# Scores that wait for single tiles of queries and keys in a two-layer decoder

**Profiler page.** One profiled execution on the slowest core, in us unless ns is written; L12 is line 12 of the kernel. 1 busy time (PEld: TensorE's weight loads), 2 busy tenths in 40 slices (PEclk: granted clock), 3 DMA queues, 4 the chain that ended last, 5 costly groups with the idle time before them and its releaser, 6 DMA issues.

```text
span 775.2 us, 25974 instructions
## 1 busy us (share of the span) xinstructions
PE 735.0 (95%) x11323; PEld 576.0 (74%) x11340; DVE 577.9 (75%) x1279; ACT 302.1 (39%) x561; POOL 126.0 (16%) x332
## 2 busy tenths in 40 slices
...
DMA packets 14688, 27.82 MB, mean 36 GB/s; under 512 B 3568, under 2 KB 8944, under 8 KB 14448
## 3 DMA queue, kind: packets, MB, share of 16 engines
...
## 4 chain that ended last, share of the span: by engine, by line
PE 82%; DVE 8%; ACT 4%; DMA 3%; issue 2%; POOL 1%; SPq 1%; POOLq 0%; ACTq 0%; DVEq 0%
PE psum L829 18%; PE psum L822 11%; PE psum L1070 11%; PE psum L947 8%; PE psum L898 4%; PE psum L864 4%; PE psum L856 4%; PE psum L962 3%; ACT pb L529 3%; PE psum L843 3%; PE psum L885 3%; PE psum L815 3%; DVE pb L778 2%; DVE nm L634 2%; PE psum L876 2%
## 5 line engine op out<-in xcount | busy, mean ns | idle before, releaser
L634 DVE TENSOR_REDUCE nm<-psum 128x8 f32<-128x1024 f32 (+1 forms) x160 | 188.4, 1212 | 26.7 <-PE psum L843 20.6
L467 POOL TENSOR_SCALAR st<-st 128x1 f32<-128x1 f32 x112 | 21.7, 194 | 605.2 <-DVE st L643 603.7
L1070 PEld LDWEIGHTS psum<-xt,w_gu 128*128 128x128 f32 x704 | 80.0, 192 | 5.9 <-issue 5.7
L1070 PE MATMUL psum<-xt,w_gu 128*128 128x128 f32 x704 | 83.0, 277 | 0.2 <-DVE nm L634 0.2
L529 ACT ACTIVATE pb<-psum,small 128x1024 f32<-128x1024 f32 x64 | 68.8, 1111 | 29.8 <-PE psum L843 16.6
L529 ACT ACTIVATE pb<-psum 128x1024 f32<-128x1024 f32 x64 | 62.1, 1022 | 38.8 <-PE psum L889 38.3
L469 POOL TENSOR_TENSOR st<-st,small 128x1 f32<-128x1 f32 x112 | 62.2, 556 | 9.3
L669 DVE STREAM_TRANSPOSE kz<-psum 128x512 f32<-128x512 f32 x48 | 34.1, 711 | 28.1 <-PE psum L962 17.7
L650 DVE TENSOR_SCALAR xs<-yb,st 128x256 f32<-128x256 f32 x64 | 30.6, 478 | 29.2 <-POOL st L469 28.7
L947 PE MATMUL psum<-pb,v 128*32 128x128 f32 x1536 | 50.9, 275 | 0.3 <-ACT pb L529 0.3
L575 ACT ACTIVATE kz<-psum 128x512 f32<-128x512 f32 (+1 forms) x32 | 15.7, 490 | 89.9 <-PE psum L1070 89.9
...
## 6 DMA issues: line engine op xcount, KB each, us to landing
...
```

The costliest lines, as they stand in the source:

```text
L634: nc.vector.tensor_reduce(dst, at_bank(s).rearrange(dims, **kw), AX.X, ALU.max, negate=True).then_inc(bank_free[s], 1)
L1070: ins = nc.tensor.matmul(at_bank(s)[:, 128 * a:128 * a + 128], w_gu[:, k, first + 128 * a:first + 128 * a + 128], xt[u][:, k, :], start=(k ...
```

**Old kernel.**

| what | value |
|---|---|
| time, median of 3 runs | 776.3 us (775.65 to 776.84) |
| time of the profiled execution | 777.05 us |
| span of the profiled execution | 775.2 us |
| TensorE matmuls busy | 735.0 us (95%) |
| VectorE busy | 577.9 us (75%) |
| ScalarE busy | 302.1 us (39%) |
| GpSimd busy | 126.0 us (16%) |
| mean granted TensorE clock | 0.996 of full speed |

**Reference program.**

```python
x = ln(x + attention(x))        # 32 heads of 8, causal, ALiBi bias, softmax       (l0)
x = ln(x + cross(x, ctx, ctx))  # 8 heads over channels, softmax                   (x0)
x = ln(x + ffn(x))              # silu(gate) * up, ternary weights with scales     (f)
x = ln(x + lightning(x))        # 16 heads of 16: (q k^T * decay) v, no softmax    (l1)
x = ln(x + gated_cross(x, ctx)) # rmsnorm, 16 heads, masked softmax, sigmoid gate  (c)
x = ln(x + moe_lora(x))         # base product + top 2 of 8 experts of rank 16     (m)
```

**Modification.** Queries and keys get a semaphore count for each tile of 128 channels. The scores of `l0` wait for the tile that they read, those of `l1` for the last tile of queries and keys, and those of `c` for the queries. Before, they waited until the projection's banks had been freed, which came after the values (or the gate) had been read too. The engine that reads the banks last now frees them with its last instruction: ScalarE with the values of `l0`, VectorE with the values of `l1`; before, VectorE did it after the keys, with a wait for ScalarE. So the copy of `l0`'s values waits for both key tiles. In `l1` VectorE does the keys ahead of the values. Stages that did two such things are split in the lists (`l0_qv` into `l0_q` and `l0_v`, `l0_k` into `l0_k0` and `l0_k1`, `l1_kv` into `l1_k` and `l1_v`, `c_qg` into `c_q` and `c_g`), and the orders of TensorE, ScalarE, VectorE and GpSimd are new, with new banks and with 96 matmuls on zeros in place of 104. The list of SyncE stays.

```diff
 def queries(w, stage, bias):            # ScalarE
     u, s = w.u, wait_full(act, w, stage)
     for k in range(KT):
-        ins = nc.scalar.activation(qt[u][:, k, :], ..., ACT.Identity, bias=bias[:, k:k + 1])
-    return s, ins
+        nc.scalar.activation(qt[u][:, k, :], ..., ACT.Identity, bias=bias[:, k:k + 1]).then_inc(q_ready[u], 1)
...
-elif stage == "l0_qv":
-    s, _ = queries(w, "l0_qkv", b_q0)
-    nc.scalar.activation(into8(v0[u]), ..., ACT.Copy).then_inc(q_ready[u], 1)
+elif stage == "l0_q":
+    queries(w, "l0_qkv", b_q0)
+elif stage == "l0_v":
+    s = wait_full(act, w, "l0_qkv")
+    wait_use(act, w, k_ready, 2, 4)
+    nc.scalar.activation(into8(v0[u]), ..., ACT.Copy).then_inc(bank_free[s], 1)
...
-elif stage == "c_qg":
-    slot = wait_full(act, w, stage)
-    nc.scalar.activation(qt[u][:, :, :], ..., ACT.Copy)
+elif stage == "c_q":
+    slot = wait_full(act, w, "c_qg")
+    nc.scalar.activation(qt[u][:, :, :], ..., ACT.Copy).then_inc(q_ready[u], 1)
+elif stage == "c_g":
+    slot = wait_full(act, w, "c_qg")
     nc.scalar.activation(gb[u][:, :], ..., ACT.Tanh, scale=0.5).then_inc(bank_free[slot], 1)
...
-def keys(w, src, bias, masks, n):       # VectorE
-    for k in range(KT):
-        ins = nc.vector.scalar_tensor_tensor(kz[w.u][:, n * k:n * k + n, :], ..., ALU.add, ALU.mult)
-    link(ins)
+def keys(w, k, src, bias, masks, n):
+    nc.vector.scalar_tensor_tensor(kz[w.u][:, n * k:n * k + n, :], ..., ALU.add, ALU.mult).then_inc(k_ready[w.u], 1)
...
-elif stage == "l0_k":
-    keys(w, at_bank(s)[:, 2 * D:3 * D], b_k0, head8, 4)
-    wait_use(dve, w, q_ready, 1, 2)
-    dve.sem_inc(bank_free[s], 1)
-elif stage == "l1_kv":
-    nc.vector.tensor_tensor(into16(v1[u]), ..., ALU.add)
-    keys(w, at_bank(s)[:, 2 * D:3 * D], b_k1, head16, 2)
-    wait_use(dve, w, q_ready, 2, 2)
-    dve.sem_inc(bank_free[s], 1)
+elif stage in ("l0_k0", "l0_k1"):
+    keys(w, k, at_bank(s)[:, 2 * D:3 * D], b_k0, head8, 4)
+elif stage == "l1_k":
+    for k in range(KT):
+        keys(w, k, at_bank(s)[:, 2 * D:3 * D], b_k1, head16, 2)
+elif stage == "l1_v":
+    wait_use(dve, w, q_ready, 4, 5)
+    wait_use(dve, w, k_ready, 4, 4)
+    nc.vector.tensor_tensor(into16(v1[u]), ..., ALU.add).then_inc(bank_free[s], 1)
...
 elif stage in ("l0_S0", "l0_S1"):       # TensorE
-    wait_freed(pe, w, "l0_qkv")
+    tile = 1 + int(stage[-1])
+    wait_use(pe, w, q_ready, tile, 5)
+    wait_use(pe, w, k_ready, tile, 4)
...
 elif stage == "c_S0":
-    wait_freed(pe, w, "c_qg")
+    wait_use(pe, w, q_ready, 5, 5)
...
 elif stage == "l1_P0":
-    wait_freed(pe, w, "l1_qkv")
+    wait_use(pe, w, q_ready, 4, 5)
+    wait_use(pe, w, k_ready, 4, 4)
```

More of the change, by code:

```diff
@@ new lines @@
+l1_xT.0:3 l1_qkv.0:2 c_kv.1:6 x0_mx.1:7 l1_P0.0:04 x0_P0.1:26 l1_V0a.0:0 l1_V0b.0 x0_P1.1:42 l1_o.0:1 x0_V0.1:0 x0_V1.1 l0_P0.2:64 l0_P1.2:20 c_xT.0:6
+l0_V0a.2:7 l0_V0b.2 c_qg.0:6 f_xT.1:4 l0_V1a.2 l0_V1b.2 c_S0.0:20 f_gu0.1:4 f_gu1.1:6 l0_o.2:7 l0_S1.3:20 f_o.1:6 x0_S0.2:42 c_mx.0:7 x0_S1.2:06 l1_xT.1:4
+c_kv.2:5 l1_qkv.1:2 c_P0.0:06 l1_P0.1:42 x0_mx.2:0 c_V0a.0:1 c_V0b.0 x0_P0.2:64 l0_qkv.4:2 l1_V0a.1:0 l1_V0b.1 x0_P1.2:64 c_o.0:1 l1_o.1:0 l0_mx.3:2 x0_V0.2:3
+l0_P0.3:64 x0_V1.2 m_xT.0:2 l0_P1.3:06 l0_S0.4:42 c_xT.1:0 l0_V0a.3:1 l0_V0b.3 l0_V1a.3 m_a.0:0 c_qg.1:6 f_xT.2:7 l0_V1b.3 c_S0.1:42 f_gu0.2:6 f_gu1.2:0
@@ new lines @@
+l0_S1.4:42 c_mx.1:1 l0_o.3:6 f_o.2:7 c_P0.1:04 x0_S0.3:26 l1_xT.2:0 c_V0a.1:1 c_V0b.1 x0_S1.3:42 l1_qkv.2:6 m_b.0:0 c_kv.3:1 m_x.0:0 m_o.0 x0_mx.3:4
+l1_P0.2:26 x0_P0.3:40 c_o.1:2 l1_V0a.2:3 l1_V0b.2 x0_P1.3:46 l1_o.2:0 l0_mx.4:1 m_xT.1:3 x0_V0.3:2 x0_V1.3 l0_P0.4:46 l0_P1.4:02 m_a.1:4 c_xT.2:5 l0_qkv.5:6
+c_qg.2:5 f_xT.3:4 l0_S0.5:02 l0_V0a.4:4 l0_V0b.4 l0_V1a.4 l0_V1b.4 c_S0.2:60 f_gu0.3:2 f_gu1.3:5 l0_o.4:4 l0_S1.5:60 c_mx.2:5 f_o.3:2 c_P0.2:46 x0_S0.4:02
+m_b.1:4 m_x.1:5 m_o.1 l1_xT.3:4 x0_S1.4:60 l1_qkv.3:2 c_V0a.2:4 c_V0b.2 l1_P0.3:60 x0_mx.4:5 c_kv.4:2 x0_P0.4:46 c_o.2:3 l1_V0a.3:2 l1_V0b.3 x0_P1.4:04
@@ new lines @@
+l1_o.3:6 m_xT.2:7 l0_mx.5:3 x0_V0.4:2 x0_V1.4 l0_P0.5:04 l0_qkv.6:6 m_a.2:3 c_xT.3:2 l0_P1.5:04 c_qg.3:2 f_xT.4:3 l0_S0.6:60 l0_V0a.5:4 l0_V0b.5 l0_V1a.5
+l0_V1b.5 c_S0.3:26 f_gu0.4:0 f_gu1.4:5 l0_S1.6:26 c_mx.3:4 l0_o.5:0 f_o.4:1 c_P0.3:42 x0_S0.5:60 m_b.2:4 m_x.2:5 c_V0a.3:2 c_V0b.3 l0_mx.6:3 l1_xT.4:4
+x0_S1.5:60 l1_qkv.4:2 c_kv.5:4 m_o.2 x0_mx.5:6 l1_P0.4:02 x0_P0.5:46 c_o.3:0 l1_V0a.4:1 l1_V0b.4 x0_P1.5:42 l0_P0.6:60 l1_o.4:4 m_xT.3:5 x0_V0.5:2 x0_V1.5
+l0_qkv.7:4 c_xT.4:3 l0_P1.6:60 m_a.3:2 c_qg.4:3 l0_S0.7:64 l0_V0a.6:0 l0_V0b.6 l0_V1a.6 l0_V1b.6 f_xT.5:1 c_S0.4:26 f_gu0.5:4 f_gu1.5:1 l0_S1.7:26 l0_o.6:0
@@ new lines @@
+c_mx.4:1 f_o.5:4 c_P0.4:20 x0_S0.6:64 m_b.3:2 c_V0a.4:3 c_V0b.4 x0_S1.6:06 l1_xT.5:2 l0_mx.7:4 c_kv.6:5 l1_qkv.5:2 m_x.3:4 m_o.3 x0_mx.6:5 l1_P0.5:06
+x0_P0.6:24 c_o.4:0 l1_V0a.5:1 l1_V0b.5 x0_P1.6:26 l0_P0.7:40 l0_qkv.8:2 l1_o.5:6 x0_V0.6:7 x0_V1.6 l0_P1.7:24 l0_S0.8:60 m_xT.4:2 l0_V0a.7:3 l0_V0b.7 c_xT.5:4
+m_a.4:5 f_xT.6:2 c_qg.5:4 l0_V1a.7 l0_V1b.7 c_S0.5:60 m_b.4:2 f_gu0.6:4 f_gu1.6:3 l0_S1.8:60 c_mx.5:2 l0_o.7:4 f_o.6:5 c_P0.5:26 x0_S0.7:04 l1_xT.6:2
+c_V0a.5:3 c_V0b.5 x0_S1.7:60 c_kv.7:2 l1_qkv.6:4 l0_mx.8:3 m_x.4:2 m_o.4 x0_mx.7:3 l1_P0.6:60 x0_P0.7:42 c_o.5:6 l1_V0a.6:7 l1_V0b.6 x0_P1.7:40 l0_P0.8:26
@@ new lines @@
+x0_V0.7:4 x0_V1.7 l1_o.6:5 l0_P1.8:02 m_xT.5:4 l0_qkv.9:6 m_a.5:5 c_xT.6:4 l0_S0.9:02 c_qg.6:4 f_xT.7:5 l0_V0a.8:6 l0_V0b.8 l0_V1a.8 l0_V1b.8 c_S0.6:04
+f_gu0.7:2 f_gu1.7:7 l0_o.8:6 l0_S1.9:04 c_mx.6:7 f_o.7:2 m_b.5:3 c_P0.6:60 x0_S0.8:42 l1_xT.7:6 c_V0a.6:7 c_V0b.6 x0_S1.8:04 l1_qkv.7:2 c_kv.8:6 m_x.5:7
+x0_mx.8:0 m_o.5 l0_mx.9:1 l1_P0.7:42 x0_P0.8:06 c_o.6:4 l1_V0a.7:5 l1_V0b.7 x0_P1.8:02 l0_P0.9:64 m_xT.6:0 l1_o.7:1 x0_V0.8:2 x0_V1.8 l0_qkv.10:0 c_xT.7:3
+l0_P1.9:64 m_a.6:2 c_qg.7:3 f_xT.8:6 l0_V0a.9:7 l0_V0b.9 l0_V1a.9 l0_V1b.9 c_S0.7:04 f_gu0.8:2 f_gu1.8:6 l0_S0.10:04 l0_o.9:7 f_o.8:6 c_mx.7:7 l0_S1.10:20
@@ new lines @@
+c_P0.7:46 x0_S0.9:20 c_V0a.7:4 c_V0b.7 l1_xT.8:5 m_b.6:6 c_kv.9:7 x0_S1.9:24 l1_qkv.8:0 l0_mx.10:6 m_x.6:7 m_o.6 x0_mx.9:6 l1_P0.8:24 x0_P0.9:06 c_o.7:2
+l1_V0a.8:3 l1_V0b.8 x0_P1.9:04 l0_P0.10:62 l1_o.8:0 x0_V0.9:1 x0_V1.9 l0_qkv.11:4 m_xT.7:0 c_xT.8:1 l0_P1.10:62 m_a.7:0 c_qg.8:1 f_xT.9:6 l0_V0a.10:7
+l0_V0b.10 l0_V1a.10 l0_V1b.10 c_S0.8:42 m_b.7:0 l0_S0.11:60 f_gu0.9:4 f_gu1.9:2 l0_o.10:3 l0_S1.11:60 c_mx.8:2 f_o.9:4 c_P0.8:26 x0_S0.10:04 l1_xT.9:2
+c_V0a.8:3 c_V0b.8 x0_S1.10:60 m_x.7:2 l1_qkv.9:4 l0_mx.11:3 c_kv.10:6 m_o.7 x0_mx.10:7 l1_P0.9:04 x0_P0.10:26 c_o.8:0 l1_V0a.9:1 l1_V0b.9 x0_P1.10:42
@@ new lines @@
+l0_P0.11:60 x0_V0.10:4 x0_V1.10 l1_o.9:5 l0_P1.11:26 l0_qkv.12:0 m_xT.8:4 l0_V0a.11:5 l0_V0b.11 l0_V1a.11 l0_V1b.11 c_xT.9:4 f_xT.10:2 l0_S0.12:60 c_qg.9:3
+m_a.8:2 c_S0.9:46 f_gu0.10:0 f_gu1.10:3 l0_S1.12:46 l0_o.11:2 c_mx.9:3 f_o.10:0 m_b.8:1 c_P0.9:42 x0_S0.11:60 l1_xT.10:4 c_V0a.9:5 c_V0b.9 l0_mx.12:4
+x0_S1.11:26 l1_qkv.10:0 c_kv.11:4 m_x.8:5 m_o.8 x0_mx.11:2 l1_P0.10:60 x0_P0.11:24 c_o.9:6 l1_V0a.10:7 l1_V0b.10 x0_P1.11:20 l0_P0.12:46 x0_V0.11:2 l1_o.10:3
+l0_qkv.13:0 x0_V1.11 c_xT.10:3 l0_P1.12:46 l0_S0.13:02 c_qg.10:4 m_xT.9:5 l0_V0a.12:6 l0_V0b.12 m_a.9:7 l0_V1a.12 l0_V1b.12 f_xT.11:0 c_S0.10:24 f_gu0.11:0
@@ new lines @@
+f_gu1.11:6 l0_S1.13:24 l0_o.12:7 c_mx.10:6 f_o.11:0 m_b.9:1 c_P0.10:26 x0_S0.12:40 m_x.9:2 l1_xT.11:3 x0_S1.12:64 l1_qkv.11:0 c_kv.12:3 m_o.9 x0_mx.12:6
+l1_P0.11:40 x0_P0.12:26 c_V0a.10:4 c_V0b.10 l1_V0a.11:5 l1_V0b.11 x0_P1.12:02 x0_V0.12:4 l1_o.11:5 l0_mx.13:6 l0_qkv.14:0 l0_P0.13:26 c_o.10:5 x0_V1.12
+l0_P1.13:20 l0_S0.14:64 m_xT.10:2 l0_V0a.13:3 l0_V0b.13 c_xT.11:2 m_a.10:0 c_qg.11:1 f_xT.12:2 l0_V1a.13 l0_V1b.13 c_S0.11:64 f_gu0.12:0 f_gu1.12:2
+l0_S1.14:64 c_mx.11:3 l0_o.13:0 f_o.12:1 m_b.10:0 c_P0.11:26 x0_S0.13:40 l1_xT.12:2 c_V0a.11:3 c_V0b.11 x0_S1.13:64 l1_qkv.12:0 c_kv.13:2 m_x.10:3 m_o.10
@@ new lines @@
+x0_mx.13:6 l1_P0.12:40 x0_P0.13:62 c_o.11:4 l1_V0a.12:5 l1_V0b.12 x0_P1.13:60 l1_o.12:2 l0_mx.14:3 m_xT.11:5 x0_V0.13:4 x0_V1.13 l0_P0.14:60 l0_P1.14:24
+m_a.11:6 c_xT.12:7 l0_qkv.15:0 f_xT.13:7 c_qg.12:2 l0_S0.15:46 l0_V0a.14:3 l0_V0b.14 l0_V1a.14 l0_V1b.14 c_S0.12:04 f_gu0.13:6 f_gu1.13:2 l0_S1.15:04
+c_mx.12:3 l0_o.14:6 f_o.13:7 c_P0.12:20 x0_S0.14:46 m_x.11:2 l1_xT.13:3 x0_S1.14:04 l1_qkv.13:6 m_b.11:3 l0_mx.15:0 x0_mx.14:1 c_kv.14:4 m_o.11 l1_P0.13:06
+x0_P0.14:42 c_V0a.12:0 c_V0b.12 l1_V0a.13:1 l1_V0b.13 x0_P1.14:64 l0_P0.15:20 x0_V0.14:6 l1_o.13:7 x0_V1.14 l0_P1.15:42 l0_V0a.15:0 l0_V0b.15 c_xT.13:1
@@ new lines @@
+c_o.12:7 c_qg.13:6 f_xT.14:1 l0_V1a.15 l0_V1b.15 c_S0.13:42 f_gu0.14:6 f_gu1.14:1 c_mx.13:0 l0_o.15:4 c_P0.13:26 f_o.14:5 x0_S0.15:02 x0_S1.15:64 l1_xT.14:0*2
+l1_qkv.14:0*2 x0_mx.15:2 c_V0a.13:3 c_V0b.13 x0_P0.15:64 x0_P1.15:02 l1_P0.14:64*4 x0_V0.15:0 x0_V1.15 c_kv.15:1 m_xT.12:0 l1_V0a.14:2 l1_V0b.14 l1_o.14:3*4
+c_o.13:2 f_xT.15:6 f_gu0.15:4*2 c_xT.14:7 f_gu1.15:6 c_qg.14:7 f_o.15:6 m_xT.13:7 m_a.13:7*2 c_S0.14:02 l1_xT.15:6 l1_qkv.15:4*2 c_mx.14:6*2 c_P0.14:02*2
```

(50 more changed lines are left out.)

157 lines of the change are left out of this document (39 added, 118 removed).

**After the run.** About level: a run takes 0.31% less time than it did.

The changed kernel took 773.88 us (median of 10 runs, 772.3 to 774.76) against 776.36 us before: ratio 0.9969, 95% interval 0.9960 to 0.9979, so 2.5 us or 0.31% faster. The profiled execution of the changed kernel has a span of 772.0 us; TensorE's matmuls are busy for 734.8 us in it, 735.0 us before.

The account below looks back on a forecast made before the run. The prediction took TensorE to bound the kernel nearly everywhere, leaving only its idle time to win. It summed 776.3 - 1 (middle) - 1 (tail), with 0 at the head, to 774.3 us, range 771.0 to 778.2 us.

Parts of the forecast that it names:

- The time and the sign: Whole kernel: 774.3 us against 776.3 us; chance of faster by over 0.2% 0.48, within 0.2% 0.30, slower 0.22.
- The direct gain in the middle is about nothing: Between 60 and 700 us: TensorE's longest waits are not for queries, keys or values, so loosening those gains about nothing.
- What comes must come from the new order: Middle of the kernel: any gain there must come from the new order, not the loosened waits; 1 us taken.
- 1 us of the 8.0 us: TensorE, 60 to 700 us: 1 us won from its waits for exponentials (4.6 us) and the decay product (3.4 us).
- At the head I take 0: Head: order of loads unchanged and the same VectorE work follows the feed-forward weights, so a gain of 0.
- At the tail about 1 us: Last batch's chain: scores skip waits for the gate's tanh (0.38 us) and values' add, two or three times: about 1 us.
- The slower side: ScalarE's values' copy waits for both key tiles, some 0.5 us; reaching TensorE in 14 batches, 783 us; slower's chance 0.22.
- That the new order would hide it: ScalarE: most of the copy's delay hidden, as the new order puts other work between queries and copy in many batches.

**Why the prediction was right, and where it was not.**

**The cause.** The gain of 2.5 us is the new order and the loose waits (scores that wait for tiles, not for whole banks) together; neither gives it alone. With the old order, loose waits and the old way of freeing the banks, the kernel took 1.0001 of the time before (0.9992 to 1.0010). With the new order, the old waits and the old way of freeing, it took 1.0023, 1.8 us more. With both and the old way of freeing it took 0.9991 (0.9979 to 1.0004), and with all of the change 0.9969. So about 2.5 us lie between old and loose waits in the new order (the copy of the values moved on ScalarE between these two runs as well), and about 1.7 us more with the freeing by the last reader, by medians whose intervals just meet. In three of 16 batches the new order puts other work between the two key tiles, and it puts some scores closer behind their projections (in TensorE's list two stages lie between them in batch 9, counted from 0, where four lay before). Put back, the old wait cost 1.73 us at that place, where the loose one cost 0.28 us; the rest was not traced to single places.

**The time and the sign** were right: 774.3 us was forecast, 773.88 us measured. The sum behind it was partly right by luck, as follows.

**"The direct gain in the middle is about nothing"** held in the old order: there the loose scores gave nothing clear of noise (1.0001). **"What comes must come from the new order"** is the step that failed. It put the waits at nothing and credited the order alone, but by itself the order loses 1.8 us. A wait that shows in no row of the old trace can still be what forbids a better order; the profile of before can't show it.

**"1 us of the 8.0 us"** of TensorE's two longest waits was too small. They fell by 2.9 us to 5.1. But TensorE's idle time from 62 to 740 us stayed the same, 17.51 us before and 17.35 after, because other waits came, the largest 1.3 us. At equal work the stretch from 87 to 746 us gave 1.4 us, with 2.8 us won by 424 us and 2.6 us lost again by 610. Much of this lies in time that counts as busy, at the places where one stage follows another; which pairs carry it was not settled.

**"At the head I take 0"** was wrong by 1.8 us at 38 us, and the loss was made up by 87 us. The prediction saw that VectorE's work behind the feed-forward weights sets the head, but not that the new order takes the third batch's projection out of that wait. TensorE sat idle for 4.44 us, and the clock fell to half for 6.8 us in that gap and behind it, over the output projection and this one, for which VectorE then stood idle for 2.29 us. The page of the Trainium skill named "TensorE: Matmul & The Clock Gate" (What's actually happening) says that the clock follows how busy TensorE has been and is 1.2 GHz after idling; the trace agrees: 0.5 of 2.4 GHz from within the 4.44 us of idle time on. Twenty more matmuls on zeros in the gap made the kernel 2.4 us faster by the ratios (0.9938 against 0.9969), and the mean granted clock of each of its executions (0.996 to 0.999) was above that of all without them (0.988 to 0.994). But in its trace the half clock still lay over the third batch's projection, and the projection's values came only 0.3 us earlier. So that the half clock made the head late fits the trace but isn't shown by a run.

**"At the tail about 1 us"**, because the scores no longer wait for the tanh or the values, was twice what the chain gave, and the step was told wrongly. From the transpose that enters the last batch's gated cross attention to its exponentials' scores it took 8.72 us before (741.63 to 750.35) and 8.23 after (739.38 to 747.61), 0.49 us less. But TensorE's waits of before from 735 us on have no row for the tanh or for values, and with the loose waits in the old order the same chain took 8.71 us (740.94 to 749.65): another batch's product stood ahead of the scores and covered the wait. The new order has that product behind the scores, and they then start 0.49 us before the tanh ends. So here too the loose wait pays only with the order.

**The slower side** was named rightly. The copy of the values that waits for both key tiles was priced at 7 us if it reached TensorE in 14 batches, 0.5 us in each. In the old order it did: ScalarE waited 23.7 us for keys in 15 batches and the kernel took 8.1 us more, 1.0104, which is 0.5 us for each batch; with that wait gone and the freeing back on VectorE it took 1.0001. In the new order the wait is 4.4 us in 6 batches and does no harm that the runs show. That the new order would hide it was the forecast, and other work does stand between the queries and the copy in 13 of 16 batches. But that reason alone is not enough: with the copy three places later in the otherwise old order, the wait fell to 8.0 us and the kernel still took 1.0066, with TensorE now waiting 4.7 us for the copy that frees the banks.
